# Fetching one feature of three tiles by SyncE, row by row, instead of by GpSimd's indirect gather

### What does this kernel compute?

```python
e = jnp.stack([tbl_0[ids[:, 0]], ..., tbl_26[ids[:, 26]]], axis=1)    # 2048 x 27 x 128
dot = jnp.einsum('bnd,bmd->bnm', e, e)
z = dot.reshape(2048, 27 * 27)[:, pairs_with_i_below_j]                # 2048 x 351
h = jnp.concatenate([z, dense_ctx], axis=1)
h = jnp.maximum(h @ W_top1 + b_top1, 0.0)                              # 512 wide
h = jnp.maximum(h @ W_top2 + b_top2, 0.0)                              # 256 wide
y = h @ W_top3
```

### What was edited?

GpSimd leaves out the last gathered feature (the whole of the last bank) of tiles 6, 11 and 15. SyncE fetches these 3 x 128 rows into a buffer of their own with two slots: behind three of every four loads of ids from pick 10 on, it loads eight row numbers from SBUF into registers and issues eight DMAs of one row (512 bytes) each, whose source address comes from a register. What is left is fetched behind the last load of ids. TensorE's transposes of these three banks wait for that buffer.

```diff
+ROW_TILES = [6, 11, 15]
+ROW_FEATURE = GATHERED[-1]
+ROW_SLOTS = 2
+ROWS_AT_ONCE = 8
...
 def gathers_until(n, j):
-    return sum(bank_of(m, j)[1] for m in range(n % 2, n + 1, 2))
+    return sum(bank_of(m, j)[1] - (j == NB - 1 and m in ROW_TILES) for m in range(n % 2, n + 1, 2))
...
+        fetched = sb("fetched", [128, ROW_SLOTS, DIM])
+        row_ids_of = sb("row_ids_of", [1, len(ROW_TILES) * TILE], I32)
...
                 for a, f in enumerate(gathered_in(n)):
+                    if n in ROW_TILES and f == ROW_FEATURE:
+                        continue
                     if n >= 2 and a % PER_BANK == 0:
                         pool.wait_ge(turned_filled, NB * (n - 2) + a // PER_BANK + 1)
...
+            row_of_table = [sp.alloc_register(f"row_of_table{i}") for i in range(ROWS_AT_ONCE)]
+            rows_begun = [0]
+
+            def fetch_rows():
+
+                if rows_begun[0] == len(ROW_TILES) * TILE:
+                    return
+                g, p = divmod(rows_begun[0], TILE)
+                if p == 0 and g >= ROW_SLOTS:
+                    sp.wait_ge(turned_filled, NB * (ROW_TILES[g - ROW_SLOTS] + 1))
+                sp.load(row_of_table, row_ids_of[0:1, rows_begun[0]:rows_begun[0] + ROWS_AT_ONCE])
+                for i in range(ROWS_AT_ONCE):
+                    row = sp.snap(row_of_table[i], min_val=0, max_val=ROW_TABLE_ROWS - 1)
+                    sp.dma_start(fetched[p + i:p + i + 1, g % ROW_SLOTS, :],
+                                 tables[ROW_FEATURE][bass.ds(row, 1), :]).then_inc(rows_fetched[g % ROW_SLOTS], 16)
+                rows_begun[0] += ROWS_AT_ONCE
...
+            sp.dma_start(row_ids_of[:, :], row_ids).then_inc(row_ids_loaded, 16)
+            sp.wait_ge(row_ids_loaded, 16)
             for i in range(NP, len(PICKS)):
...
                 load_ids(i)
+                if i % 4 != 3:
+                    fetch_rows()
                 u, k = PICKS[i]
...
+            while rows_begun[0] < len(ROW_TILES) * TILE:
+                fetch_rows()
             load_dense(UNITS - 1)
...
             def turn_rows(n, j):
+                by_rows = j == NB - 1 and n in ROW_TILES
                 pe.wait_ge(gathered[n % 2][j], 16 * gathers_until(n, j))
+                if by_rows:
+                    g = ROW_TILES.index(n)
+                    pe.wait_ge(rows_fetched[g % ROW_SLOTS], 16 * TILE * (g // ROW_SLOTS + 1))
...
                     op = nc.tensor.transpose(turned_bank(n, j)[:, c * TILE:(c + 1) * TILE],
-                                             rows[:, n % 2, j * PER_BANK + c, :], ident[:, :])
+                                             fetched[:, g % ROW_SLOTS, :] if by_rows and c == bank_of(n, j)[1] - 1
+                                             else rows[:, n % 2, j * PER_BANK + c, :], ident[:, :])
```

More of the change, by code:

```diff
@@ L120, in row_numbers, with build @@
     return np.concatenate([n * np.arange(128)[:, None] + np.arange(n)[None, :] for n in CHUNKS], axis=1)
-def build(nc, ids, picked_ids, tables, picked_tables, denseT, w1, b1, w2, b2, w3, ident_in, row_of_in, zeros_in, out):
+def build(nc, ids, picked_ids, row_ids, tables, picked_tables, denseT, w1, b1, w2, b2, w3, ident_in, row_of_in, zeros_in, out):
     from contextlib import ExitStack
@@ L176, in build @@
         weights_loaded = sem("weights_loaded")
+        row_ids_loaded, rows_fetched = sem("row_ids_loaded"), [sem(f"rows_fetched{k}") for k in range(ROW_SLOTS)]
         table_loaded = [sem(f"table_loaded{k}") for k in range(NP)]
@@ L250, in pairs_bank @@
             return layer[RESULTS.index(("pairs", n)) % 2] if n < TILES - 3 else numbers
+        ROW_TABLE_ROWS = tables[ROW_FEATURE].shape[0]
         all_tables = tables | {PICKED[-1]: picked_tables[-1].rearrange("p (c d) -> (p c) d", d=DIM)}
@@ L838 @@
         "picked_ids": np.ascontiguousarray(ids.T[PICKED]),
+        "row_ids": np.ascontiguousarray(ids.T[ROW_FEATURE].reshape(TILES, TILE)[ROW_TILES]).reshape(1, -1),
         "denseT": np.ascontiguousarray(np.asarray(inputs["dense_ctx"]).T),
```

### Where does the old version spend its time?

One profiled execution on the slowest core, in us unless ns is written; L12 is line 12 of the kernel. 1 busy time (PEld: TensorE's weight loads), 2 busy tenths in 40 slices (PEclk: granted clock), 3 DMA queues, 4 the chain that ended last, 5 costly groups with the idle time before them and its releaser, 6 DMA issues.

```text
span 365.9 us, 13628 instructions
## 1 busy us (share of the span) xinstructions
PE 338.2 (92%) x6151; PEld 306.8 (84%) x6151; DVE 230.5 (63%) x208; ACT 171.6 (47%) x295; POOL 261.1 (71%) x278
## 2 busy tenths in 40 slices
PE   0865699999999999999999999999999999989987
PEld 0755699999899899989899899989899899957876
DVE  4799899889295665849395665849385665511012
ACT  3343155545443545445543545445543545464622
POOL 5777777777777777777777777777777777777700
PEclk9999899999999999999999999999999999999999
DMA  7999543444333433334333343333333442222200
GB/s 172 292 275 302 155 98 81 119 104 97 80 88 82 92 93 82 85 84 95 85 88 82 93 95 82 88 82 94 84 87 83 89 96 56 53 58 57 52 11 2
DMA packets 25693, 36.53 MB, mean 100 GB/s; under 512 B 8682, under 2 KB 19571, under 8 KB 25636
## 3 DMA queue, kind: packets, MB, share of 16 engines
q0 software_dynamic: 8768, 17.97, 19.9%
q1 hardware_dynamic: 16292, 16.53, 18.6%
q10 hardware_dynamic: 576, 1.16, 1.1%
HBM read 35.63 MB, written 0.01 MB: 97 GB/s over the span
## 4 chain that ended last, share of the span: by engine, by line
PE 84%; DVE 7%; issue 4%; DMA 2%; ACT 2%; SPq 1%; ACTq 0%; DVEq 0%
PE pick L624 20%; PE pick L625 20%; PE layer L704 18%; PE dots L641 12%; PE turned L604 9%; DVE onehot L530 4%; DMA ids_of<-in_picked_ids 2%; PE pick L704 1%; PE layer L666 1%; DVE lo L539 1%; ACT pickedT L370 1%; PE pick L604 1%; DVE pairs L547 1%; ACT eT L357 1%; PE layer L802 0%
## 5 line engine op out<-in xcount | busy, mean ns | idle before, releaser
L264 POOL DMA_INDIRECT rows<-in_tbl,index x272 | 259.0, 952 | 85.2 <-issue 79.8
L530 DVE TENSOR_TENSOR onehot<-ids_of,numbers 128x1024 fp32r<-128x1024 int32 (+1 forms) x158 | 192.9, 1263 | 91.3 <-PE pick L625 85.7
L624 PE MATMUL pick<-onehot,hi 128*128 128x256 f32 x662 | 172.7, 298 | 21.3 <-DVE lo L539 10.6
L625 PE MATMUL pick<-onehot,lo 128*128 128x256 f32 x662 | 165.3, 287 | 0.0
L624 PEld LDWEIGHTS pick<-onehot,hi 128*128 128x128 f32 x662 | 129.0, 195 | 25.2 <-issue 13.2
L625 PEld LDWEIGHTS pick<-onehot,lo 128*128 128x128 f32 x662 | 129.6, 196 | 0.2
L357 ACT COPY eT<-turned 128x512 f32<-128x512 f32 (+2 forms) x75 | 46.7, 623 | 51.6 <-PE turned L604 51.5
L641 PEld LDWEIGHTS dots<-eT 128*27 128x27 f32 x4096 | 43.3, 104 | 16.5 <-issue 7.5
L370 ACT COPY pickedT<-pick 128x256 f32<-128x256 f32 x79 | 29.5, 373 | 57.7 <-PE pick L625 57.6
L641 PE MATMUL dots<-eT 128*27 128x27 f32 x4096 | 51.6, 192 | 3.5 <-issue 2.1
L604 PE MATMUL turned<-ident,rows 128*128 128x128 f32 x257 | 43.7, 286 | 0.2 <-DVE pairs L550 0.2
(11 more groups left out here) (66 smaller groups left out, 106.7 us busy)
## 6 DMA issues: line engine op xcount, KB each, us to landing
ids_of<-in_picked_ids SPq DMA_DIRECT2D x79, 128.0 KB
rows<-in_tbl,index POOLq DMA_INDIRECT x272
eT<-in_picked SPq DMA_DIRECT2D x4, 512.0 KB, 6.8
pickedT<-in_picked ACTq DMA_DIRECT2D x2, 512.0 KB, 5.8
pickedT<-in_picked SPq DMA_DIRECT2D x2, 512.0 KB, 7.5
w1s<-in_w SPq DMA_DIRECT2D x1, 768.0 KB
pickedT<-in_picked SPq DMA_DIRECT2D x1, 640.0 KB, 3.9
zT<-in_picked SPq DMA_DIRECT2D x1, 640.0 KB, 6.6
```

What stands on the lines that cost most here:

```text
L264: pool.indirect_dma_start(rows[:, n % 2, a, :], None, all_tables[f], bass.IndirectOffsetOnAxis(ap=index[:, n, f:f + 1].bitcast(U32), axis= ...
L530: nc.vector.tensor_tensor(onehot[:, i % RING, 0:n, :], ids_of[:, at % ID_SLOTS, :].unsqueeze(1).to_broadcast([128, n, UNIT]), numbers[:, c ...
L624: nc.tensor.matmul(bank[:, 0:UNIT], hi[:, part], onehot[:, i % RING, c, :], start=first, stop=False)
L625: op = nc.tensor.matmul(bank[:, 0:UNIT], lo[:, part], onehot[:, i % RING, c, :], start=False, stop=last)
```

### How fast was the old version?

| what | value |
|---|---|
| median of three runs | 368.17 us |
| the profiled execution | 367.91 us |
| its span in the trace | 365.9 us |
| TensorE matmuls busy | 338.2 us (92%) |
| TensorE weight loads busy | 306.8 us (84%) |
| VectorE busy | 230.5 us (63%) |
| ScalarE busy | 171.6 us (47%) |
| GpSimd busy | 261.1 us (71%) |
| chain that ended last | PE 84%, DVE 7%, issue 4%, DMA 2%, ACT 2%, SPq 1% |

### What was expected?

The prediction took TensorE to set the time, with SyncE's fetches fitting between id loads. Its sum was 368.2 - 0.3 = 367.9 us; it predicted 368.0 us, range 366.7 to 379.

### Faster or slower?

Change in run time: +3.1%.

The change made the kernel slower: 379.94 us (median of four runs, 377.68 to 381.77) against 368.52 us before, measured beside it. The ratio is 1.0313, with a 95% interval of 1.0284 to 1.0342: 11.4 us more. The profiled execution took 379.20 us.

A forecast was written before the change was run, and what follows sets the result against it.

The forecast's parts named there:

- That GpSimd's three gathers were worth nothing: At the last tile, three gathers fewer bring back at most 0.4 us; tiles 6 and 11 give nothing.
- What a fetch of eight rows costs: On SyncE, three fetches must fit between four id loads: 4.7 us each, eight issues taking an estimated 2.6 us.
- What SyncE can spare: On SyncE from 61.4 to 296.9 us, id loads come every 3.86 us; four leave 14.1 us for three fetches.
- That an overrun is absorbed because ids are asked for three loads ahead: At SyncE's id loads, the lead of three loads is about 11 us, so a small overrun is absorbed.
- the strongest way to the slower side: On SyncE, a 6 us fetch loses 3.9 us in each of 16 rounds, ending near 418 us; slower: chance 0.36.

### Why was the prediction wrong?

The main cause of the 11.4 us: SyncE's own time. A fetch of eight rows occupies it for 4.2 us (a register load of 0.72 us and eight issues of 0.23 us with some 0.18 us around each), and in the first tiles the loads of ids that stand behind the fetches then come too late for VectorE's one-hot compares and so for TensorE's picks. With one issue in place of the eight, at the same places and with the same bytes, the kernel took 367.67 us (ratio to the kernel before 0.9978, 0.9948 to 1.0007), as before the change.

That GpSimd's three gathers were worth nothing: right. Without the gathers and without anything in their place the kernel took 367.89 us (ratio 0.9985, 0.9955 to 1.0016); from 140 to 180 us TensorE is busy for 40.00 of 40 us before and in that kernel, and for 39.99 with the change.

What a fetch of eight rows costs: right as far as it went. The prediction asked for at most 4.7 us, and 4.2 us were measured.

What SyncE can spare: this is the step that failed. The prediction took the mean distance of the id loads from 61 to 297 us, 3.86 us, and gave each fetch 4.7 us. But the loads are not evenly spaced. In the kernel before, id loads 17 to 30 (counted from 0) go out between 61.38 and 101.85 us, one every 40.5 / 13 = 3.1 us, and loads 30 to 78 between 101.85 and 296.9 us, one every 195.1 / 48 = 4.06 us. At 3.1 us, four loads leave 4 x (3.1 - 0.33) = 11.1 us for three fetches, 3.7 us for each, and 4.2 do not fit: loads 17 to 21 of the changed kernel took 14.55 us, or 3.64 us a load, where 3.1 were wanted. The first of them count most: before, load 17 stands behind six other DMAs, and loads 18 to 20 then follow it within 64.21 - 61.38 = 2.8 us; with the fetches between them they took 75.94 - 66.07 = 9.9 us. Later, at 4.06 us a load, 3.64 fit, and little more was lost: 10.4 of the 11.4 us were gone by tile 2, at 117 us. With the same 48 fetches begun at load 20 and spread over four of five loads, the kernel took 369.34 us (ratio 1.0026, 0.9990 to 1.0061).

That an overrun is absorbed because ids are asked for three loads ahead: wrong in the first tiles, where the ids had no such lead in time, for two reasons. The prediction left out the wait for the row numbers, which stands in the diff ahead of id load 10: that load went out at 39.36 us where it had gone out at 32.46, so half of its lead over the compare that reads it was spent (6.7 us in place of 13.2). Without that wait the kernel took 375.43 us, a loss of 7.3 us in place of 11.4; with the wait but no fetches it took 367.93 us, so the wait counts only where the fetches leave no time to catch up. And the kernel before had little to spare there: one compare, at 65.31 us, had already waited 1.1 us for its ids. Where the lead was there, an overrun was absorbed: with the fetches begun at load 20, that load went out 10.3 us ahead of its compare, loads 20 to 29 followed one every 4.24 us (3.54 before), the lead fell to 4.7 us, and nothing that can be measured was lost.

The price then came on top of late ids in a second way: TensorE paused (13.77 us busy of 18 between 60 and 78 us), and its granted clock, 1.00 before the change, was 0.97 in these 18 us and 0.88 in the next 24. An estimate from these figures is 18 x 0.03 + 24 x 0.12 = 3.4 us at most. It is part of the 11.4 us and follows the pauses; with the fetches begun later there were no pauses and the clock stayed at 1.00 in both stretches. No run takes it apart from the pauses. The prediction named SyncE as the strongest way to the slower side, and gave about 380 us for a fetch of 5.2 us; the time came near that by luck, as the fetch took 4.2 us and the loss was made in the first tiles and not in all rounds of ids.

The rival that the one-row DMAs delay the ids in the queue was tried: with half of them, and register loads to fill SyncE's time, the kernel still took 377.46 us, 9.1 us more than before, and in the changed kernel the compares that waited started 2.9 to 4.0 us after their id loads, where 3.9 us is seen before. And with one issue in place of eight the DMA queue moved as many packets as in the changed kernel, 17062, and nothing was lost. The page "DMA: Bandwidth & Descriptors" of the Trainium skill says, in its section "Issuing engines are not separate DMA queues", that the time a sequencer needs to initiate a DMA is usually small beside the DMA itself. This case's trace agrees for one id load, 0.36 us to issue and about 3 us to land; eight one-row issues, 3.2 us by the trace, are as long as that landing.

### What carries over to other kernels?

An engine that only issues DMAs has a budget like any other, and it is to be read where its consumers are fastest, not from the mean over the kernel: compare the time between two loads in each stretch with the time that the new work takes between them. Many small DMAs cost the issuing engine by their number, so put them where that engine waits longest and its loads already run well ahead of their use, or move many rows by one DMA where their addresses allow it. A wait at the head of such a queue is harmless while the engine can catch up behind it, and costs once the new work takes that slack.

### What did the runs show of the hardware?

The issue time on SyncE depended little on what was moved: 0.23 us for one row of 512 bytes to one partition, 0.34 us for the same row to eight partitions, and 0.33 to 0.36 us for 1 KB to each of 128. Loading eight registers from SBUF took it 0.72 us, as long as three one-row issues. In the kernel in which nothing read the registers, the trace had no register load at all.
